# A decoder kernel's two causal attentions: three slots for the q/k stacks, products of four heads in a row, and no mask matmul

## What was changed

- Three slots for the stacks instead of two; the third lies in buffers of `write_parts` that are free by then (`staged`). On SP the stacks of group i+3 are loaded when group i has ended, behind the v of group i+2. All groups are written out, no hardware loop is left.
- In L0 the products of two units, four heads, are issued in a row at the odd units, and the scores that stood between two products come behind them.
- The second pass has no mask matmul. POOL sets the upper triangle of the first 128 columns of both blocks to 0 after the exponential (`masks`), for the 16 units of a group with a diagonal block, and the products wait for that.
- The first pass has no mask matmul either. VectorE adds the mask, now in float, to the diagonal block in place in PSUM, waits for itself, and takes the maximum.

The diff, cut to its core:

```diff
-        self.mask_q = sh.take(None, P // 2).bitcast(BF16)
-        self.mask_k = sh.take(None, P // 2).bitcast(BF16)
+        self.mask_q = sh.take(None, P)
...
+    SLOTS = 3
...
+    DIAGONAL = [u for u, (h, t, kc) in enumerate(UNITS) if kc == t // 4]
+    CORNERS = len(DIAGONAL)
+    cut = [u for u in range(U2) if units2[u][1][0][1] >= 4 * units2[u][0]]
...
+        for i in range(SLOTS):
+            load_stacks(i)
         v_wait(eng)
-        v_load(eng, 0, v[:, 0], v_in[0])
-        v_load(eng, 1, v[:, 1], v_in[1])
-        rows(0, 0)
+        load_v(0)
+        load_v(1)
+        rows(0)
+        for i in range(GROUPS):
+            if i + 1 < GROUPS:
+                rows(i + 1)
+            if i + 2 < GROUPS:
                 eng.wait_ge(s["av_done"], (i + 1) * U2)
-                load(i + 2, r)
+                load_v(i + 2)
+            if i + SLOTS < GROUPS:
+                load_stacks(i + SLOTS)
...
+    def masks(eng):
+        for slot in sent:
+            eng.wait_ge(*slot)
+        eng.memset(ks[SLOTS - 1][STACK:STACK + PARTS], -1.0).then_inc(s["init"], 1)
+        eng.wait_ge(s["init"], 6)
+        for i in range(GROUPS):
+            for u in cut:
+                eng.wait_ge(s["exped"], i * (2 * U2) + 2 * u + 2)
+                corner = ex[:, u % RE, :, 0:P]
+                eng.affine_select(out=corner, in_=corner, compare_op=ALU.is_ge, fill=0.0, base=0,
+                                  pattern=[[0, 2], [1, P]], channel_multiplier=-1).then_inc(s["masked"], 1)
...
                 eng.wait_ge(s["s_done"], i * U1 + u + 1)
+                if kc == t // 4:
+                    corner = ps[:, A0 + u % 2, w - P:w]
+                    eng.tensor_tensor(corner, corner, sh.masks.mask_q, ALU.add).then_inc(s["cornered"], 1)
+                    eng.wait_ge(s["cornered"], i * CORNERS + DIAGONAL.index(u) + 1)
                 eng.tensor_reduce(mx[:, kc, t, h:h + 1], ps[:, A0 + u % 2, 0:w], AX_X, ALU.max)\
                     .then_inc(s["max_taken"], 1)
...
-            if diagonal:
-                mm = eng.matmul(ps[:, bank, w - P:w], sh.ident_bf, sh.masks.mask_q, start=False, stop=True)
...
-        def products(i, r, u, between):
-            qc, blocks, o = units2[u]
-            eng.wait_ge(s["exped"], i * (2 * U2) + 2 * u + 2)
+        def products(i, u, between):
+            first_unit = u - 1 if packed else u
+            qc, _, o = units2[u]
+            if u in cut:
+                eng.wait_ge(s["masked"], i * len(cut) + cut.index(u) + 1)
+            else:
+                eng.wait_ge(s["exped"], i * (2 * U2) + 2 * u + 2)
...
+            for n in range(first_unit, u + 1):
+                for k, (h, kt) in enumerate(units2[n][1]):
...
+                    if k == 0 and between and not packed:
+                        between(2)
+            mm.then_inc(s["av_done"], u - first_unit + 1)
+            if between and packed:
+                between(2)
...
-                    if diagonal:
-                        mm = eng.matmul(ps[:, bank + k, 0:P], sh.ident_bf, sh.masks.mask_k, start=False, stop=True)
...
-                if u >= LAG:
-                    products(i, r, u - LAG, between)
+                if u >= LAG and (not packed or u % 2):
+                    products(i, u - LAG, between)
```

More of the change, by code:

```diff
@@ L980, in causal_attention @@
     RE = 4
-    qs = sh.take(None, 2 * G * S // 2).bitcast(BF16).rearrange("p (r h s) -> p r h s", r=2, h=G)
-    ks = sh.take(None, 2 * G * S // 2).bitcast(BF16).rearrange("p (r h s) -> p r h s", r=2, h=G)
+    SLOTS = 3
+    qs, ks = ([sh.take(None, G * S // 2).bitcast(BF16).rearrange("p (h s) -> p h s", h=G) for _ in range(SLOTS - 1)] + [late]
+              for late in (part.rearrange("p r s -> p (r s)").bitcast(BF16).rearrange("p (h s) -> p h s", h=G) for part in staged))
     v = sh.take("p (r t h n) -> p r t h n", 2 * BT * G * VW, r=2, t=BT, h=G)
@@ L1100, in exponentials @@
                     take_output(i, done)
-                if more and u == TURN + 1:
+                if i + 1 < GROUPS and u == TURN + 1:
                     take_rows(eng, i + 1)
@@ L1108, in scalar @@
         take_rows(eng, 0)
-        loop(eng, exponentials)
+        for i in range(GROUPS):
+            exponentials(i)
     def vector(eng):
@@ L1151, in vector @@
         max_parts(0)
-        def body(i, r, more):
+        for i in range(GROUPS):
             lo = 0
             for o in range(OUTS):
-                if more:
+                if i + 1 < GROUPS:
                     hi = min((last_of[o] + LAG + 3) * U1 // EARLY, U1)
@@ L1179, in score @@
                 eng.wait_ge(s["max_taken"], i * U1 + u - 1)
-            mm = eng.matmul(ps[:, bank, 0:w], qs[0:STACK, r, h, t * P:(t + 1) * P],
-                            ks[0:STACK, r, h, kc * BANK:kc * BANK + w], start=True, stop=not diagonal)
-            if diagonal:
-                mm = eng.matmul(ps[:, bank, w - P:w], sh.ident_bf, sh.masks.mask_q, start=False, stop=True)
+            mm = eng.matmul(ps[:, bank, 0:w], qs[i % SLOTS][0:STACK, h, t * P:(t + 1) * P],
+                            ks[i % SLOTS][0:STACK, h, kc * BANK:kc * BANK + w], start=True, stop=True)
             mm.then_inc(s["s_done"], 1)
@@ L1217, in tensor @@
         for u in range(U1):
-            score(0, 0, u)
+            score(0, u)
         turn_max(0)
-        def body(i, r, more):
+        for i in range(GROUPS):
+            more = i + 1 < GROUPS
             lo = 0
             eng.wait_ge(s["rows_in"], (i + 1) * (16 * G))
-            eng.wait_ge(v_in[r], (i - r) * (v_load.count // 2) + v_load.count)
+            eng.wait_ge(s["init"], 6)
+            eng.wait_ge(v_in[i % 2], (i // 2 + 1) * v_load.count)
             for u, (qc, blocks, o) in enumerate(units2):
@@ L1234, in between @@
                     for n in range(cuts[q], cuts[q + 1]):
-                        score(i + 1, 1 - r, n)
+                        score(i + 1, n)
                 for k, (h, kt) in enumerate(blocks):
                     first, w = span(qc, kt)
-                    diagonal = kt >= 4 * qc
-                    mm = eng.matmul(ps[:, bank + k, 0:w], ks[0:STACK + PARTS, r, h, kt * P:(kt + 1) * P],
-                                    qs[0:STACK + PARTS, r, h, qc * BANK + first:(qc + 1) * BANK],
-                                    start=True, stop=not diagonal)
-                    if diagonal:
-                        mm = eng.matmul(ps[:, bank + k, 0:P], sh.ident_bf, sh.masks.mask_k, start=False, stop=True)
+                    mm = eng.matmul(ps[:, bank + k, 0:w], ks[i % SLOTS][0:STACK + PARTS, h, kt * P:(kt + 1) * P],
+                                    qs[i % SLOTS][0:STACK + PARTS, h, qc * BANK + first:(qc + 1) * BANK],
+                                    start=True, stop=True)
                     if k == 0:
@@ L1260, in body @@
             for u in range(U2 - LAG, U2):
-                products(i, r, u, None)
+                if not packed or u % 2:
+                    products(i, u, None)
             for n in range(OUTS):
```

111 lines of the change are left out of this document (45 added, 66 removed).

## The computation

```python
# layer 0, in the "ffn" block: 16 heads of 16, scores / sqrt(16)
q = (x @ wq).reshape(b, t, HEADS, HEAD_DIM)   # k, v alike
scores = jnp.einsum('bqhd,bkhd->bhqk', q, k)
mask = jnp.arange(t)[:, None] < jnp.arange(t)[None, :]
scores = jnp.where(mask, -jnp.inf, scores)
attn = jax.nn.softmax(scores / np.sqrt(HEAD_DIM), axis=-1)
ctx = jnp.einsum('bhqk,bkhd->bqhd', attn, v).reshape(b, t, EMB)

# layer 1, in the "attn" block: q is x itself, v is 64 wide, no scale
scores = jnp.einsum('bhqd,bhkd->bhqk', Q, K) + mask
attn = jax.nn.softmax(scores, axis=-1)
o = jnp.einsum('bhqk,bhkd->bhqd', attn, V)
```

## Baseline

| | us |
|---|---|
| median of 3 runs | 5155.61 (5147.95 to 5156.69) |
| profiled execution, own time | 5149.44 |
| span of its trace | 5147.7 |
| TensorE busy over the span | 4235.4 (82%) |
| VectorE busy | 3352.6 (65%) |
| POOL busy | 2149.4 (42%) |
| ScalarE busy | 2014.9 (39%) |

### Its profile

One profiled execution on the slowest core, in us unless ns is written; L12 is line 12 of the kernel. 1 busy time (PEld: TensorE's weight loads), 2 busy tenths in 40 slices (PEclk: granted clock), 3 DMA queues, 4 the chain that ended last, 5 costly groups with the idle time before them and its releaser, 6 DMA issues. The chain is left out here.

```text
span 5147.7 us, 54277 instructions
## 1 busy us (share of the span) xinstructions
PE 4235.4 (82%) x16800; PEld 2327.3 (45%) x16800; DVE 3352.6 (65%) x5430; ACT 2014.9 (39%) x3247; POOL 2149.4 (42%) x1631
## 2 busy tenths in 40 slices
PE   5888888888888888598477787999967788979898
PEld 1233333333333333244222225888833344668788
DVE  4999999999999999935654444444355444143433
ACT  4666666666666665233123332111112333323100
POOL 6888888888888888300200001444320000000320
PEclk8999999999999999899778898999987899976899
DMA  2222222222222222100322211000061212000000
GB/s 79 63 65 77 64 72 64 78 64 72 65 78 63 71 65 67 46 18 1 93 24 29 29 15 41 26 26 25 1 166 25 42 28 34 9 15 0 25 17 29
DMA packets 223212, 240.72 MB, mean 47 GB/s; under 512 B 100481, under 2 KB 131516, under 8 KB 222716
## 3 DMA queue, kind: packets, MB, share of 16 engines
q1 hardware_dynamic: 222972, 237.82, 17.6%
HBM read 209.58 MB, written 25.69 MB: 46 GB/s over the span
## 5 line engine op out<-in xcount | busy, mean ns | idle before, releaser
L473 POOL TENSOR_TENSOR arena<-arena 128x512 f32<-128x512 f32 x1024 | 1280.0, 1271 | 289.2 <-DVE arena L760 282.1
L760 DVE TENSOR_TENSOR_SCAN arena<-psum,arena 128x512 f32<-128x512 f32 x1024 | 1275.6, 1246 | 91.1 <-POOL arena L473 50.8
L865 PE MATMUL psum<-arena,base 128*128 128x512 f32 x2048 | 1112.4, 643 | 265.5 <-DVE arena L735 260.1
L638 ACT ACTIVATE psum<-arena 128x512 f32<-128x512 f32 x1024 | 704.5, 689 | 773.0 <-DVE arena L760 769.5
L865 PEld LDWEIGHTS psum<-arena,base 128*128 128x128 f32 x2048 | 357.3, 196 | 906.5 <-DVE arena L735 751.2
L1117 DVE TENSOR_REDUCE arena<-psum 128x1 f32<-128x512 f32 (+3 forms) x768 | 412.8, 556 | 419.7 <-PE psum L1183 332.8
L735 DVE TENSOR_TENSOR arena<-arena,psum 128x512 f32<-128x512 f32 x1024 | 678.4, 663 | 0.0
L224 POOL TENSOR_TENSOR rounded<-arena,rounded 128x512 fp32r<-128x512 f32 (+2 forms) x181 | 315.8, 1751 | 826.4 <-DVE rounded L220 826.4
L230 PE MATMUL psum<-rounded 128*128 128x256 f32 (+1 forms) x1728 | 561.0, 325 | 38.0 <-DVE arena L1646 17.7
L231 PE MATMUL psum<-rounded 128*128 128x256 f32 (+1 forms) x1728 | 560.3, 324 | 0.0
L232 PE MATMUL psum<-rounded 128*128 128x256 f32 (+1 forms) x1728 | 559.6, 324 | 0.0
(11 more groups left out here) (280 smaller groups left out, 5877.7 us busy)
## 6 DMA issues: line engine op xcount, KB each, us to landing
arena<-mb_b_rows SPq DMA_DIRECT2D x512, 256.0 KB, 3.1
arena<-L_ffn_w SPq DMA_DIRECT2D x34, 512.0 KB, 4.6
arena<-f_parts SPq DMA_DIRECT2D x96, 128.0 KB, 6.0
arena<-l_parts SPq DMA_DIRECT2D x96, 128.0 KB, 5.8
l_v<-arena SPq DMA_DIRECT2D x16, 512.0 KB, 4.4
arena<-l_v SPq DMA_DIRECT2D x32, 256.0 KB, 7.5
f_parts<-arena SPq DMA_DIRECT2D x24, 256.0 KB, 2.4
l_parts<-arena SPq DMA_DIRECT2D x24, 256.0 KB, 2.3
```

The costliest lines, as they stand in the source:

```text
L473: eng.tensor_tensor(drive[:, u % RD, :], dtu[:, g % 2, m, :], b_sb[:, v % RB, :], ALU.mult)\
L638: eng.activation(ps[:, DECAY + u % 2, :], dt[:, g % 2, m, :], ACT.Exp, scale=a_neg[:, g // 4 % 2, m, n:n + 1]).then_inc(decay_ready, 1)
L760: eng.tensor_tensor_scan(h[:, u % RH, :], ps[:, DECAY + u % 2, :], drive[:, u % RD, :], first, ALU.mult, ALU.add).then_inc(scanned, 1)
L865: mm = eng.matmul(ps[:, Y + u % 2, :], sh.ident, hc[:, u % RW, :], start=False, stop=n == NS - 1)
```

## Timing with the edit

The edit saved 3.2% of the run time.

The changed kernel takes **4990.43 us** (median of 4 runs, 4986.48 to 4993.31) beside 5155.07 us for the kernel before on the same chip: a ratio of 0.9683, 95% interval 0.9666 to 0.9699, 165 us less. The prediction was 4967, its range 4905 to 5035; the time lies just over the forecast's own band of 4935 to 4990. The profiled execution took 4993.03 us with a span of 4991.3; executions of this kernel differ by some 7 us, so differences of that size between two traces, outside the place of a change, say nothing.

The account below looks back on a forecast made before the run. Outside the wait for q/k stacks, TensorE was taken as the bound. Gains of 122.2 us in L0 and 66.3 in L1, together 188.5, gave 4961 from the profiled 5149.44, or 4967 from the median; range 4905 to 5035.

Parts of the forecast that it names:

- the stack wait: TensorE's wait for q/k stacks before the next group's first score, one shown at 11.37 us; counted at nothing after.
- L0 groups: Groups 1 to 6 of the L0 attention were to fall from 68.2 to 49.5 us each.
- 2.4 us, an estimate: Added to each L0 group for TensorE's bundles between scores, one finished score in store, and the low clock at the start.
- VectorE's 47.1 us: L0 group: VectorE's 39.1 us of work with the adds, plus idling of 9.0 us, of which 1.0 was counted already.
- TensorE's 28 us: TensorE's work in an L0 group after the change at 2.4 GHz, where it was 54.
- Rival B: In L0's first pass the clock stays at 1.2 GHz; TensorE takes 55.6 us a group, total 5010; chance 0.18.
- First passes alone: The first pass before group 0 of each attention: corner adds were to lose 4.5 us each, ends 3 and 10.4.
- L0's last group: Was to fall from 32.9 us to about ScalarE's 20.1 plus starts, 25: a gain of 8 us.
- L1 groups: Groups 1 to 6 of the L1 attention were to fall from 72.0 to 60.4 us, ends 55.9 and 63.
- C: Rival: the stack wait stays because loads queue behind something unseen; 137 us of gain gone, 5104; chance 0.04.
- D: Rival: slower, as POOL's selects hold VectorE's corner adds; 5208 if all meet a select; chance 0.05.
- A: Rival: VectorE is never starved and L1's adds hide; 47.1 and 55.9 us a group, total 4919; chance 0.20.

Follow-up runs that it names:

- kernel 8: The changed kernel with POOL's selects kept and the second pass's mask matmuls put back besides, in both attentions: 4994.48 us, ratio 0.9703.
- kernel 5: The changed kernel with the first pass's mask added by matmul on TensorE again and no corner adds on VectorE: 4907.21 us, ratio 0.9521.
- runs 3 and 5: 3: the kernel before with the third slot alone and loops written out, 4994.82 us, ratio 0.9696; 5: see kernel 5.
- run 1: The changed kernel with the third stack's loads issued behind v instead of ahead of it, in both attentions: 4975.36 us, ratio 0.9661.
- kernel 7: The changed kernel with the second pass's mask by matmul again instead of POOL's selects: 4991.51 us, ratio 0.9689.
- kernel 6: The changed kernel with every first-pass score of L0 issued twice into the same bank: 5004.08 us, ratio 0.9714.
- run 2: The changed kernel with stacks asked for only two groups ahead, two loaded at the start: 5170.03 us, ratio 1.0035.
- run 12: The changed kernel with first-pass masks and L0's second-pass masks by matmul, third stack behind v, and group 0's first pass through six banks: 4873.46 us, ratio 0.9456.

## Afterwards

### Why the prediction was right and where it was off

**Direction, size, reason.** The main reason stood: the third slot takes the stack wait to nothing and nothing comes late in its place. It is even more than I gave it: I counted 11.4 us a group; the slot alone takes 68.2 - 52.9 = 15.3 us off an L0 group and 72.0 - 58.1 = 13.9 off one of L1, since the slow clock behind each wait goes with it. 155 of the 165 us (5149.70 - 4994.82) come from the slot alone. I gave the other edits together 6.5 us of each L0 group of 56; they gave 1.7 of 52.9.

**L0 groups: 49.5 forecast, 51.25 seen**, 6 x 1.75 = 10.5 us over the groups. The step that failed is "2.4 us, an estimate" for what the engines lose to each other over VectorE's 47.1 us: they lost 51.25 - 45.5 = 5.8, measured from the fastest group of kernel 8, which has 32 matmuls more. The 47.1 were some 1.6 us too high by that group: an add costs VectorE 0.25 us and not 0.33, and it was busy 217.29 / 6 = 36.2 us a group, 71% and not the "over 75%". So the small miss of 1.75 us is in part luck, a bound too high beside a loss too small. TensorE's 28 us were low too: it was busy 33.6 us in a group of kernel 5 at 2.4 GHz throughout, 1.9 of them mask matmuls. The loss is the clock's, which went to 1.2 GHz at the start and in the middle of each group, some 22 us in all (an estimate from the mean of 0.78). Rival B said this of the whole first pass and priced it at 55.6; half of it came true, and "the clock in L0's first passes is 0.5" was one of the prediction's own signs of being wrong. The argument against it, that at half clock TensorE would have no waits left and so be granted 2.4 GHz again, is just what the rows show, one after the other: low and busy 94%, then high and waiting, then low again. I had taken one of the two states as the outcome; it is a cycle. The Trainium skill ("TensorE: Matmul & The Clock Gate", "A second HAM failure mode: psum-queue depth-cycling") describes such a swing for a TensorE that goes through PSUM banks with short waits; the clock of 0.50 and 1.00 in neighbouring stretches agrees.

**First passes alone**: 4.5 us each forecast; from the first score to the second pass L0 went from 40.1 to 43.6 us (2571.3 to 2614.9), L1 from 42.4 to 46.4: 3.5 and 4.0. **L0's last group** gained 4.4 us (38.6 to 34.2 from its first second-pass matmul to the output projection), not 8: it starts in the low clock. In kernel 5, at a clock of 1.00, the same group lasts 24.7 us, which is the 25 of the forecast.

**L1 groups: 60.4 forecast, 60.1 seen.** The number is right, in part because two errors cancel. The base, group 0's 59.7 us, was 1.6 too high: the slot alone gives 58.1. Selects in place of matmuls took off 58.1 - 57.3 = 0.8 us (runs 3 and 5) and not 1.9; at the full clock it is 1.4 (kernel 5's groups at 1.00 take 56.7), and two of its six groups lost 1.7 to the clock. The adds, against the first pass's matmuls, cost 2.8, where 4.5 - 1.9 = 2.6 was forecast.

**L1's entry**: "twelve DMAs more stand ahead of v, whose first use is after a first pass" was read in L0 and counted at nothing for both. In L1 v must first be stored from the same queue, before the first pass, and VectorE waits for it: 9 us, shown by run 1. This term should have stood in the sum.

**The sum.** Forecast 188.5 us. By the traces L0 gained 107 (544.1 to 436.9 us from its first score to the output projection; forecast 122), L1 68 (582.7 to 514.4 us from its first score to the transposes behind it; forecast 66), its entry lost 9; that is 166. The medians lie 165 apart, the two traces only 156 (5147.7 and 4991.3): the rest is time in stages that the change does not touch, 6 us of it behind L1's attention, a stretch that lasts 720 to 729 us in the traces of this case. The lower bound of the gain in the prediction takes 6 us for a first pass, where its text had given 10.4 as the end; with 10.4 the range would have ended at 5042, which changes nothing here.

**Rivals.** C fell with the wait. D fell: an add takes 293 ns with selects in the program, none of the 512 over 300, and 293 in kernel 7 without them. A's price for L0, 47.1 us, is near that of the groups which keep their clock, and the changed kernel has none; in L1 its adds were to hide, and they cost 2.8 us a group.

### What to carry to other kernels

When a wait bounds a loop, first price its removal alone, at the clock that the engine keeps once it no longer waits; the other edits are worth only what is left. Work moved off the busiest engine is not free where the receiving engine hands it buffers back in turn: here 32 instructions of 0.29 us a group replaced matmuls of 0.06 us, and cost 83 us in all. When a load is moved to the head of a queue, look in every stage that shares the code at what stands behind it.

### What the runs showed of the hardware

- With the granted clock the same L0 group takes 41.0 or 44.7 us (kernel 5), 45.5 or 53.0 us (kernel 8), within one execution; more TensorE work in the waits raised it from 0.78 to 0.90 (kernel 6).
- Twelve more stack loads at the head of SP's queue cost 7.4 us of the queue and 9 us of the wait behind it (run 1); with four v loads ahead of the stacks, 2.8 us of the queue, the wait for them was 14.8 instead of 11.4 us (run 2).
- Two PSUM banks cost a first pass that runs alone 9 of 40 us against six, at the same instructions; the clock was 0.50 with two and 0.61 with six (run 12).
- A VectorE add in PSUM began 0.08 us before the maximum ahead of it had ended, and the maximum that needs its result 0.04 us after it (the changed kernel).
